# Weight loads split over two queues, and zero matmuls moved ahead of, into and behind a chain of tiny matmuls

**Profile.** How to read it: one execution, slowest core, us unless ns; L and a number is a source line. 1 busy time by engine, 2 the same in 40 slices (tenths; PEclk the granted TensorE clock), 3 DMA queues, 4 the chain that set the end, 5 groups by cost and what they waited for, 6 DMA issues and landing times.

```text
span 261.9 us, 4157 instructions
## 1 busy us (share of the span) xinstructions
PE 248.9 (95%) x1324; PEld 204.1 (78%) x1324; DVE 204.2 (78%) x222; ACT 214.6 (82%) x239; POOL 231.2 (88%) x129
## 2 busy tenths in 40 slices
PE   0798999999999999999999999999999999999995
PEld 0775778688888888888888888888888888888884
DVE  1067787689887888789987888788897888888892
ACT  0379898988799888998899888998899888788762
POOL 6368999999989998999989998999989998777880
PEclk9999999999999999999999999999999999999998
DMA  5988893789888978685768577785764576600000
GB/s 132 194 208 212 205 240 93 176 197 213 197 202 192 232 182 200 143 200 123 169 149 194 126 180 160 168 202 130 167 148 110 123 179 146 156 0 3 0 0 0
DMA packets 30431, 39.61 MB, mean 151 GB/s; under 512 B 21440, under 2 KB 21904, under 8 KB 30416
## 3 DMA queue, kind: packets, MB, share of 16 engines
q1 hardware_dynamic: 29424, 38.95, 64.8%
q10 hardware_dynamic: 768, 0.46, 0.8%
q0 software_dynamic: 224, 0.01, 0.1%
HBM read 5.85 MB, written 0.00 MB: 22 GB/s over the span
## 4 chain that ended last, share of the span: by engine, by line
PE 82%; POOL 3%; DVE 3%; ACT 2%; issue 1%; DMA 1%; DVEq 0%; SPq 0%; ACTq 0%
PE acc L730 21%; PE acc L731 21%; PE acc L734 20%; PE sums L626 10%; PE acc L725 5%; PE acc L724 5%; POOL z_lo L302 1%; DVE z L513 1%; ACT sums L379 1%; POOL parts L290 1%; DMA stack<-parts 1%; ACT z_hi L378 1%; DVE uv_sum L612 1%; DVE sym L546 0%; PE sums L660 0%
## 5 line engine op out<-in xcount | busy, mean ns | idle before, releaser
L302 POOL TENSOR_TENSOR z_lo<-z,z_hi 128x1024 fp32r<-128x1024 f32 x64 | 154.1, 2412 | 14.2 <-ACT z_hi L385 11.3
L518 DVE TENSOR_TENSOR z_lo<-sums,z_hi 128x1024 fp32r<-128x1024 f32 x64 | 78.0, 1219 | 32.6 <-ACT sums L379 32.6
L730 PE MATMUL acc<-z_hi,w_hi 128*128 128x512 f32 x256 | 99.8, 390 | 0.5 <-DVE w_lo L567 0.5
L731 PE MATMUL acc<-z_hi,w_lo 128*128 128x512 f32 x256 | 99.6, 389 | 0.0
L378 ACT ACTIVATE z_hi<-sums 128x1024 fp32r<-128x1024 f32 x62 | 63.7, 1028 | 26.6 <-DVE z L513 26.6
L513 DVE TENSOR_TENSOR z<-sums,x_rep 128x1024 f32<-128x1024 f32 x64 | 77.9, 1217 | 6.1 <-PE sums L626 4.0
L734 PE MATMUL acc<-z_lo,w_hi 128*128 128x512 f32 x256 | 79.1, 389 | 0.0
L379 ACT ACTIVATE sums<-sums 128x1024 f32<-128x1024 f32 x62 | 63.4, 1023 | 0.0
L730 PEld LDWEIGHTS acc<-z_hi,w_hi 128*128 128x128 f32 x256 | 48.0, 188 | 10.9 <-DVE w_lo L567 0.7
L731 PEld LDWEIGHTS acc<-z_hi,w_lo 128*128 128x128 f32 x256 | 48.1, 188 | 10.0
L734 PEld LDWEIGHTS acc<-z_lo,w_hi 128*128 128x128 f32 x256 | 48.0, 188 | 10.0
(11 more groups left out here) (95 smaller groups left out, 134.8 us busy)
## 6 DMA issues: line engine op xcount, KB each, us to landing
x_rep<-x_all SPq DMA_DIRECT2D x128, 128.0 KB, 2.3
stack<-parts SPq DMA_DIRECT2D x128, 128.0 KB, 2.3
x_all<-x SPq DMA_DIRECT2D x7, 512.0 KB, 4.0
x_all<-W SPq DMA_DIRECT2D x4, 256.0 KB, 6.6
x_all<-x SPq DMA_DIRECT2D x1, 384.0 KB, 9.1
z<-W ACTq DMA_DIRECT2D x1, 256.0 KB, 7.2
x_all<-x SPq DMA_DIRECT2D x1, 128.0 KB, 7.9
rolls_f<-rolls_in ACTq DMA_DIRECT2D x2, 64.0 KB, 7.5
```

The costliest lines, as they stand in the source:

```text
L302: nc.gpsimd.tensor_tensor(z_lo[:, s, t, :], z[:, s, t - AC, :], z_hi[:, s, t, :].bitcast(F32), ALU.subtract).then_inc(LO[t], 1)
L518: nc.vector.tensor_tensor(z_lo[:, s, t, :], flat(sums[:, t, :, :]), z_hi[:, s, t, :].bitcast(F32), ALU.subtract).then_inc(LO[t], 1)
L730: nc.tensor.matmul(out(h), w_hi[:, t, :], cut, start=start, stop=False)
L731: nc.tensor.matmul(out(h), w_lo[:, t, :], cut, start=False, stop=False)
```

**Old kernel.**

| what | value |
|---|---|
| measured, median of 3 | 264.5 us (263.6 to 265.32) |
| the profiled execution's own time | 263.78 us |
| its span | 261.9 us |
| PE busy | 248.9 us (95%) |
| ACT, POOL, DVE busy | 214.6, 231.2, 204.2 us |
| granted TensorE clock, mean | 0.997 |

**Computes.**

```python
h1 = einsum('ohm,bhd,bmd->bod', W1, x0, x0) + b1
h2 = einsum('ohm,bhd,bmd->bod', W2, h1, x0) + b2
h3 = einsum('ohm,bhd,bmd->bod', W3, h2, x0) + b3
y  = concatenate([h1, h2, h3], axis=1).sum(axis=2) @ W_out + b_out
```

**Modification.**

- The two halves of W3 and of W2 are issued by SyncE and ScalarE, one half each; W1 goes behind them on ScalarE's queue, where it was ahead of the W2 column.
- Two of the four replica rows of x for chunk 0 are issued by ScalarE.
- The zeros are written first. Seven zero matmuls stand ahead of v, three within it (after pairs 8, 16 and 24), two behind it. The four ahead of the first roll and the two behind the first turn are gone.
- The v replica is made between the copies of g, and its two one-column products come ahead of the remaining turns.
- The high part of the remaining weights is taken by ScalarE, not VectorE; the high part of x of granule 1 by ScalarE, not GpSimd, and the squares of granule 1 come one chunk later.

```diff
-            for half, some in enumerate((up, down)):
-                sp.dma_start(w3_sb[some, :], w3_dram[:, half * MM:(half + 1) * MM]).then_inc(w3_in[half], 16)
-            for half, some in enumerate((up, down)):
-                sp.dma_start(w2_sb[some, :], w2_dram[:, half * MM:(half + 1) * MM]).then_inc(w2_in[half], 16)
+            sp.dma_start(w3_sb[up, :], w3_dram[:, 0:MM]).then_inc(w3_in[0], 16)
+            sp.dma_start(w2_sb[up, :], w2_dram[:, 0:MM]).then_inc(w2_in[0], 16)
...
-            rep(0, 0)
+            for k in range(QUADS // 2):
+                rep_row(sp, 0, 0, k)
...
             sq_low(0, 0)
-            pool.wait_ge(x_in, 16)
-            nc.gpsimd.tensor_copy(parts[:, 1, 0, :].bitcast(F32R), x_cols(1)).then_inc(x_hi_done, 1)
...
+            act.dma_start(w3_sb[down, :], w3_dram[:, MM:2 * MM]).then_inc(w3_in[1], 16)
             for some in (up, down):
                 act.dma_start(w3_col[some, :], W_out[2 * UNITS:3 * UNITS, :]).then_inc(w3_col_in, 16)
-            act.dma_start(w1_sb.rearrange("p r c -> p (r c)"), W1.rearrange("o h m -> o (h m)")).then_inc(w1_in, 16)
+            act.dma_start(w2_sb[down, :], w2_dram[:, MM:2 * MM]).then_inc(w2_in[1], 16)
             for some in (up, down):
                 act.dma_start(v_w2[some, WIDE:WIDE + 1], W_out[UNITS:2 * UNITS, :]).then_inc(w2_col_in, 16)
+            act.dma_start(w1_sb.rearrange("p r c -> p (r c)"), W1.rearrange("o h m -> o (h m)")).then_inc(w1_in, 16)
...
             act.wait_ge(first_x_in, 16)
+            act.nop(nofuse=True)
+            for k in range(QUADS // 2, QUADS):
+                rep_row(act, 0, 0, k)
...
-            for bank in range(1, G_BANKS):
-                q_weights(bank)
+            q_weights(1)
+            act.wait_ge(v_copied, 4)
+            act.wait_ge(v_copied_low, 4)
+            nc.scalar.activation(v_rep[:], v_w2[up, 0:FIELDS].unsqueeze(1).to_broadcast((UNITS, QUADS, FIELDS)), ACT.Copy
+                                 ).then_inc(v_whole, 1)
+            q_weights(2)
+            q_weights(3)
...
+            act.wait_ge(rest_turned, 1)
+            nc.scalar.activation(flat(w_hi[:, DD:, :]), acc[:, 2, P:], ACT.Copy).then_inc(rest_hi, 1)
...
-            act.wait_ge(x_in, 16)
-            square_high(1, 1)
+            x_high(1, 1)
...
-                    if early:
-                        square_full(1, 1)
+                    if first and g < 2:
+                        (square_high, square_full)[g](1, 1)
...
-            dve.wait_ge(rest_turned, 1)
-            nc.vector.tensor_copy(flat(w_hi[:, DD:, :]), acc[:, 2, P:]).then_inc(rest_hi, 1)
...
+            def stay_busy(bank, times):
+                for _ in range(times):
+                    nc.tensor.matmul(acc[:, bank, :], idle[:, 0:P], idle[:], start=True, stop=True)
+
+            pe.wait_ge(idle_zero, 1)
+            stay_busy(2, 7)
...
                 mm = nc.tensor.matmul(acc[FIELDS:UNITS, 1, m:m + 1], w3_v[down, m, :], w3_col[down, :], start=True, stop=True)
+                if m % 8 == 7 and m < FIELDS - 1:
+                    stay_busy(2, 1)
             mm.then_inc(v_done, 1)
 
+            stay_busy(2, 2)
...
-            pe.wait_ge(idle_zero, 1)
-            pe.wait_ge(g_copied, 1)
-            pe.wait_ge(linear_done, 1)
-            stay_busy(4)
...
-            stay_busy(2)
+            pe.wait_ge(v_whole, 1)
+            pe.wait_ge(cols_late_in, 7 * 16)
+            nc.tensor.matmul(acc[:, 2, 0:1], v_rep[:].rearrange("p g m -> p (g m)"), cols[0:UNITS, 3:4], start=True, stop=True)
+            nc.tensor.matmul(acc[:, 2, 1:2], turns[:, MIX, :], cols[:, 0:1], start=True, stop=True)
```

More of the change, by code:

```diff
@@ L193, in build, with rep_row @@
         idle = z_lo[:, 1, AD, 0:BANK]
+        w3_dram, w2_dram = W3.rearrange("o h m -> o (h m)"), W2.rearrange("o h m -> o (h m)")
+        def rep_row(queue, G, g, k):
+            queue.dma_start(x_rep[FIELDS * k:FIELDS * (k + 1), g, :],
+                            x_all[FIELDS * g:FIELDS * (g + 1), bass.ds(G * COLS, COLS)]).then_inc(rep_in[g], 16)
         block = ctx.enter_context(nc.Block())
@@ L205, in rep @@
                 for k in range(QUADS):
-                    sp.dma_start(x_rep[FIELDS * k:FIELDS * (k + 1), g, :],
-                                 x_all[FIELDS * g:FIELDS * (g + 1), bass.ds(G * COLS, COLS)]).then_inc(rep_in[g], 16)
+                    rep_row(sp, G, g, k)
             def stack_kinds(G, g, slot):
@@ L218, in stack_kinds @@
                                  parts[FIELDS * g:FIELDS * (g + 1), slot, k, :]).then_inc(stack_in[g], 16)
-            w3_dram, w2_dram = W3.rearrange("o h m -> o (h m)"), W2.rearrange("o h m -> o (h m)")
-            for half, some in enumerate((up, down)):
-                sp.dma_start(w3_sb[some, :], w3_dram[:, half * MM:(half + 1) * MM]).then_inc(w3_in[half], 16)
-            for half, some in enumerate((up, down)):
-                sp.dma_start(w2_sb[some, :], w2_dram[:, half * MM:(half + 1) * MM]).then_inc(w2_in[half], 16)
+            sp.dma_start(w3_sb[up, :], w3_dram[:, 0:MM]).then_inc(w3_in[0], 16)
+            sp.dma_start(w2_sb[up, :], w2_dram[:, 0:MM]).then_inc(w2_in[0], 16)
             for some, landed in ((slice(0, FIELDS), first_x_in), (slice(FIELDS, P), x0_in)):
@@ L455, in _ @@
             nc.scalar.activation(low_hi[:], acc[:, 3, 2 * P:3 * P], ACT.Copy).then_inc(low_hi_done, 1)
-            nc.scalar.activation(beta[:], acc[:, 3, 3 * P:3 * P + 2], ACT.Copy).then_inc(beta_ready, 1)
+            nc.scalar.activation(beta[:], acc[:, 2, 0:2], ACT.Copy).then_inc(beta_ready, 1)
             act.wait_ge(beta_ready, 1)
@@ L524, in sum_uv @@
                                         AX_X, ALU.add).then_inc(summed, 1)
+            nc.vector.memset(idle.bitcast(F32), 0.0).then_inc(idle_zero, 1)
             nc.vector.memset(low[0:UNITS, 0:2, :], 0.0).then_inc(low_zero, 1)
             nc.vector.memset(rolls[down].bitcast(F32), 0.0).then_inc(rolls_zero, 1)
-            nc.vector.memset(idle.bitcast(F32), 0.0).then_inc(idle_zero, 1)
             dve.wait_ge(v_done, 1)
@@ L665, in _ @@
             pe.wait_ge(rep_in[0], 16 * QUADS)
-            def stay_busy(times):
-                for _ in range(times):
-                    nc.tensor.matmul(acc[:, 0, :], idle[:, 0:P], idle[:], start=True, stop=True)
-            pe.wait_ge(idle_zero, 1)
-            pe.wait_ge(g_copied, 1)
-            pe.wait_ge(linear_done, 1)
-            stay_busy(4)
             for t in (CC, DD):
@@ L700, in turn_late @@
                 pe.wait_ge(low_done, 1)
[L701 to L705, removed]
                 nc.tensor.matmul(acc[:, 3, 2 * P:3 * P], low[:].rearrange("p k m -> p (k m)"), turns[:, MIX, :], start=True, stop=False)
```

**After the run.** Run time went up by 1.2%.

| | before | changed |
|---|---|---|
| measured, median | 264.88 us (263.6 to 265.32) | 267.88 us (267.31 to 268.06) |
| ratio to before | | 1.0121, 95% interval 1.0083 to 1.016 |
| the profiled execution's own time | 263.78 us | 267.31 us |
| its span | 261.9 us | 265.5 us |
| first matmul of the main stream | 21.61 us | 25.78 us |

The kernel became 1.2% slower, about 3 us, outside the range that was forecast.

What follows compares the result with a forecast made beforehand. The prediction took the main stream's start, about 21.6 us, set by GpSimd's chain through x, as what the change could move. Effects on x and W1 cancel; 264.5 - 0.5 gave about 264.0 us, range 262.2 to 265.9 us.

Steps and rivals of the forecast that it cites:

- Three zero matmuls in v cost about 0.7 us: In v, ahead of the main stream: the three added zero matmuls were counted as a cost of about 0.7 us.
- v may start some 0.3 us earlier: Start of v: it waited for W3 until 7.50 us; halves on two queues may start it some 0.3 us earlier.
- The products of v and g end before it matters: Ahead of the main stream: v and g run beside GpSimd's chain and end before the pair weights need them; no margin given.
- the prediction's own terms for g (0.3 + 1 - 0.7): End of g: earlier v 0.3 us, fast pace 1 us, less zeros in v 0.7 us; claimed perhaps 1 us earlier.
- Zeros ahead would give all of g the fast pace, worth 1 us: In g: zero matmuls ahead should bring the fast pace to all its matmuls, worth about 1 us.
- a granted clock of 1.00 at both paces: In g: 31 starts in a us, later 26 in half a us, clock 1.00 in both windows, read as 2.4 GHz.
- GpSimd's chain sets the start, x earlier and W1 later cancel: Main stream's start: pair weights wait for GpSimd's last copy; x up to 1 us earlier, W1 later, so x taken at 13.5 us.
- not near 11: On ScalarE's queue: W1, which landed at 9.30 us before, was supposed to land near 11 us when issued last.
- Handing high parts to ScalarE saves 0.5 us: Behind the turns: high parts given to ScalarE save perhaps 0.5 us, the only gain in the sum.
- The rival that TensorE reaches the main stream at its slow pace: Main stream's start, no zeros behind g: 1 us, with 1 us from W1 at 12 us, ends at 266.5; over 1% slower 0.08.

**Why the prediction was wrong.**

Below, v is the matrix made by 64 one-column products, and g the larger one made from it by 64 products of 49 columns; both come ahead of the main stream, the long run of products that fills the rest of the time.

**The main cause.** The three zero matmuls between v's pairs made v 2.45 us longer (6.17 against 3.72 us), in a kernel where the chain from v through g had 0.5 us to spare on VectorE and 1.5 us on ScalarE, and a late load (W3's column) had already put v's start 1.8 us back. With those three taken out of the changed kernel and nothing else, the time fell from 267.88 to 265.1 us (ratio to before 1.0121 and 1.0014), which is nearly all of the loss. Put alone into the kernel before, they made it 0.6% slower (265.96 us). The loads come second: with those of W3, W2 and W1 alone put back on the queues and in the order of before the time was 266.75 us (1.0058, 1.0013 to 1.0102), with both put back 265.44 us (1.0001). How much the loads cost by themselves is not settled, as the interval of the first overlaps with that of the changed kernel (1.0083 to 1.016).

**Three zero matmuls in v cost about 0.7 us: mis-sized.** The prediction gave no working, but 0.7 us is 0.23 us each, the pace of 512-column matmuls in the main stream at the fast level. Between v's matmuls they cost 0.82 us each, 2.45 us in all. Two things were missed. The level was the slow one: a row of seven ahead of v took 3.36 us, 0.48 us each. And each zero interrupts v: with zeros of 64 columns the price was still 0.45 us each, so 0.37 us is the other 448 columns and 0.45 us mostly the interruption. v's matmuls use 64x32 tiles of the array and the zeros all 128x128 of it; whether the change of shape is what costs is not shown, as no run interrupts v with matmuls of its own shape. The Trainium skill, in TensorEngine Tiling (Array Packing), Key Properties, says that "Changing tiling mode (not just tile) drains the TensorE". By that rule each zero inside v pays two such changes; the 0.45 us of a narrow zero fits it, without proving it.

**v may start some 0.3 us earlier: wrong, it started 1.8 us later.** The halves of W3 on two queues were counted, but not that v also needs W3's column, two loads of 0.25 KB that had been first on ScalarE's queue and now stood behind 256 KB. They took 6.2 to 6.9 us to land in place of 2.4 to 3.8, and v waited for them until 9.29 us. With the column put first again v started at 8.04 us and waited for W3 itself, so the split halves did not bring v ahead of 7.50 us either; the time was 267.2 us. That is the right direction, but the intervals (1.0088, 1.0052 to 1.0123, against 1.0121) overlap, so its share of the time is not settled by itself. The start also differs between profiles with the same loads: without the three zeros in v it was 8.52 us.

**The products of v and g end before it matters: true before, and the step that turned two losses into a slower kernel.** The prediction put no number to the margin, and it was small. ScalarE copies v, squares x and copies g in program order. Before, it had copied v by 11.9 us and waited for x until 13.40 us. In the changed kernel v's copies came 4.2 us later; 1.5 us of that was absorbed, and the issue of two replica rows by ScalarE, now between v's copies and the squares, added 0.9 us. The squares began at 17.04 us, 3.64 us late, and the v replica put between g's copies took 0.31 us more. VectorE copies its part of g as TensorE finishes it, and had less to spare: before, its last copy ended at 17.41 us, 0.54 us ahead of the first pair weights, which waited for GpSimd. In the changed kernel it ended at 22.05 us, 4.64 us late, and the pair weights followed 0.11 us behind: 4.64 - 0.54 + 0.11 = 4.21 us late. The main stream came 4.17 us late. Also, the prediction's own terms for g (0.3 + 1 - 0.7) add up to 0.6 us, not to the 1 us that it gives.

**Zeros ahead would give all of g the fast pace, worth 1 us: wrong.** g ran slowly for 2.96 us (2.64 before). The seven zeros ended at 4.83 us, and TensorE then stood for 4.46 us. The three in v did not bring the clock up either: in the kernel before with those three added, g never reached the fast pace. What the prediction read as a granted clock of 1.00 at both paces was no evidence of 2.4 GHz. With the loads put back and the three zeros taken out, the matmuls of g have the same 0.28 us and the same 32 starts in a us in the first row below (busy us, starts, granted clock, DMA), and the second row spans v and the start of g:

```profile
13.50:14.50 1.00, 1.00 (x32) 0.50 0.97 209
8.90:15.60 6.70, 6.70 (x176) 0.50 0.94 178
```

The slow pace is the 1.2 GHz level, and in that run it held from soon after v's start at 8.34 us until g reached the fast pace at 15.6 us. The Trainium skill, in TensorE: Matmul & The Clock Gate, HAM trace caveats under Seeing it yourself, warns not to fully trust the single records of the clock. The trace agrees, with 1.00 and 0.50 beside the same matmuls; their pace is the better reading here.

**GpSimd's chain sets the start, x earlier and W1 later cancel: wrong about the order.** W1 landed at 13.38 us, not near 11, and GpSimd could have begun its last copy at 19.3 us. But it began at 20.58 us, because ScalarE's copies of g were not there. With the three zeros gone and W1 at 12.54 us, the copy started at 18.51 us and the kernel was level with before, within an interval that leaves room for 1.1 us.

**Handing high parts to ScalarE saves 0.5 us: not contradicted.** From the first main matmul to the end it is 239.7 us in place of 240.3, in one profile of each. No run isolates it.

**The rival that TensorE reaches the main stream at its slow pace**, for want of the zeros behind g, was rightly named, but it is not what made the changed kernel slow: its main stream began at 0.23 us per matmul. It did appear in two other runs, with the zeros behind g gone as in the changed kernel. With the loads back and no zeros in v, eight matmuls took 3.37 us in place of 1.95; the time was 265.44 us, no better than with the late loads. That last run's executions point to how often it may happen: two of ten had a mean granted clock of 1.000 and took 263.52 and 264.13 us, the other eight 0.974 to 0.994 and 264.33 to 266.15 us, though part of the low clock lay in v and g. What keeping the zeros behind g would give was not tried.

**What to carry to other kernels.**

Look for everything that a product waits for, the smallest load too, before its big operand is moved to another queue: a quarter of a kilobyte behind 256 KB can decide the start as much as the 256 KB. A filler between small matmuls costs its interruption as well as its columns (0.82 us here where 0.23 us was reckoned), so it belongs into gaps of TensorE. And a chain that is "beside" the critical one is safe only by its slack: write that slack down for every engine on it (here 1.54 us on ScalarE, 0.54 us on VectorE) and add up all that is put on it.

**What the runs showed of the hardware.**

- A whole 128x128 matmul of 64 columns between matmuls of 64x32 tiles stretches them by 0.45 us, one of 512 columns by 0.82 us; seven of 512 columns in a row take 0.48 us each at their slow pace.
- The granted clock in the windows can read 1.00 while the matmuls run at the 1.2 GHz level: the same 0.28 us matmuls of g, 32 starts in a us, stand beside 1.00 in the changed kernel and beside 0.50 with the loads back and no zeros in v.
- v's 128 matmuls of one column took 3.79 us from first start to last end in three profiles, one without zeros ahead of v and two with seven; the zeros ahead did not make them faster.
- Two loads of 0.25 KB landed 2.4 to 3.9 us after their issue as the first of their queue, and 5.5 to 7.0 us behind one of 256 KB.
- The start of v with the same loads of the W differed between profiles: 7.50 and 6.37 us without the seven zeros ahead of v, 8.48 and 8.34 us with them; with the loads of the change 9.29, 8.52 and 9.40 us. Whether the zeros have a part in that is open; no run isolates it.
